# Two layers of cross-attention and a mixture of experts on eight cores: the order of the small pieces, the queries of layer 2 in fp16 passes, and loads cut into shorter runs

**Trace summary.** How to read it: one execution, slowest core, us unless ns; L and a number is a source line. 1 busy time by engine, 2 the same in 40 slices (tenths; PEclk the granted TensorE clock), 3 DMA queues, 4 the chain that set the end, 5 groups by cost and what they waited for, 6 DMA issues and landing times.

```text
span 278.7 us, 7033 instructions; the slowest of 8 cores (271.7 to 278.7 us)
## 1 busy us (share of the span) xinstructions
PE 250.0 (90%) x2758; PEld 197.3 (71%) x2758; DVE 215.1 (77%) x395; ACT 190.3 (68%) x341; POOL 143.1 (51%) x165
## 2 busy tenths in 40 slices
PE   7595979999997999998999999997998986999994
PEld 7373557778684777866877777595865765999883
DVE  4567598867878996988976877957699995359994
ACT  1446567976876678776877777847586788437683
POOL 4332821080173999768967433935894520024543
PEclk9779579999999999989989899889789999999999
DMA  7999798997999896798999999997999999100000
GB/s 170 298 325 173 140 191 123 244 182 143 178 186 210 164 197 109 146 227 162 213 196 207 179 232 145 189 204 171 160 197 215 198 150 164 31 4 2 4 2 15
DMA packets 128794, 44.90 MB, mean 161 GB/s; under 512 B 123910, under 2 KB 124410, under 8 KB 128634
## 3 DMA queue, kind: packets, MB, share of 16 engines
q1 hardware_dynamic: 124586, 36.16, 73.6%
q10 hardware_dynamic: 4176, 8.30, 11.7%
HBM read 13.56 MB, written 0.10 MB: 49 GB/s over the span
## 4 chain that ended last, share of the span: by engine, by line
PE 51%; DVE 15%; DMA 11%; issue 9%; ACT 7%; POOL 4%; SPq 1%; POOLq 0%; ACTq 0%; DVEq 0%
DVE negm L1120 7%; PE banks L662 7%; DMA pt_first<-Plo 6%; PE banks L664 6%; PE banks L683 6%; PE banks L663 6%; PE banks L685 6%; PE banks L684 6%; PE banks L619 4%; PE banks L588 4%; PE banks L628 4%; ACT prob L892 3%; DMA first_raw<-in_ctx_main 3%; POOL xrstd L467 2%; DMA wraw<-Plo 2%
## 5 line engine op out<-in xcount | busy, mean ns | idle before, releaser
L1120 DVE TENSOR_REDUCE negm<-banks 128x1 f32<-128x1444 f32 (+3 forms) x40 | 67.8, 1696 | 30.4 <-PE banks L664 30.0
L1103 DVE SCALAR_TENSOR_TENSOR Plo<-prob,rinv,Phi 128x1444 f16<-128x1444 f32 (+3 forms) x40 | 75.2, 1879 | 0.1
L892 ACT ACTIVATE prob<-banks,negm 128x1444 f32<-128x1444 f32 (+3 forms) x40 | 59.7, 1493 | 21.9 <-DVE negm L1120 17.1
L865 ACT ACTIVATE Phi<-prob,rinv 128x1444 f16<-128x1444 f32 (+3 forms) x40 | 61.1, 1528 | 11.3 <-DVE rinv L1112 11.0
L683 PE MATMUL banks<-pt_first,Xhi 128*128 128x128 f16 (+2 forms) x307 | 52.7, 221 | 3.2 <-DMA pt_first<-Plo 3.2
L662 PE MATMUL banks<-XThi,QThi 128*128 128x512 f16 (+4 forms) x134 | 49.5, 369 | 4.5 <-ACT prob L892 4.2
L684 PE MATMUL banks<-pt_first,Xhi 128*128 128x128 f16 (+2 forms) x307 | 52.6, 221 | 0.0
L685 PE MATMUL banks<-pt_first,Xlo 128*128 128x128 f16 (+2 forms) x307 | 52.5, 221 | 0.0
L664 PE MATMUL banks<-XThi,QTlo 128*128 128x512 f16 (+4 forms) x134 | 49.3, 368 | 0.0
L663 PE MATMUL banks<-XTlo,QThi 128*128 128x512 f16 (+4 forms) x134 | 49.1, 366 | 0.0
L528 POOL TENSOR_TENSOR space<-wraw,space 128x512 f16<-128x512 f32 x24 | 37.0, 1541 | 2.0
(11 more groups left out here) (158 smaller groups left out, 579.7 us busy)
## 6 DMA issues: line engine op xcount, KB each, us to landing
wraw<-in_experts ACTq DMA_DIRECT2D x24, 256.0 KB, 3.4
wraw<-in_folds SPq DMA_DIRECT2D x1, 2048.0 KB, 14.7
space<-in_ctx_T ACTq DMA_DIRECT2D x2, 722.0 KB, 6.4
wraw<-in_folds SPq DMA_DIRECT2D x2, 512.0 KB, 8.9
rest_params<-in_rest_params SPq DMA_DIRECT2D x1, 708.0 KB, 15.9
space<-in_ctx_main SPq DMA_DIRECT2D x1, 704.0 KB
first_raw<-in_ctx_main ACTq DMA_DIRECT2D x2, 256.0 KB, 6.0
pt_first<-Phi SPq DMA_TRANSPOSE x27, 4.3
```

The source lines that it names most:

```text
L865: fn(Phi[:r, h, 0:keys], prob[:r, h, 0:keys], ACT.Copy, scale=rinv[:r, h:h + 1]).then_inc(S["hi_ready"], 1)
L892: fn(out, scores_of(g), ACT.Exp, bias=negm[:r, h:h + 1], accum_out=lsum[:r, h:h + 1]).then_inc(S["exp_done"], job.parts)
L1103: v.scalar_tensor_tensor(out=Plo[:r, h, cols], in0=prob[:r, h, cols], scalar=rinv[:r, h:h + 1], in1=Phi[:r, h, cols], op0=ALU.mult, op1=AL ...
L1120: v.reduce_max(negm[:r, h:h + 1], scores_of(g), AX.XY if job.lat else AX.X, negate=True).then_inc(S["negm_ready"], 1)
```

**Old kernel.**

- median of 3 runs: 281.66 us (279.54 to 281.77)
- profiled execution: 280.68 us; span of its slowest core 278.7 us
- all cores: 271.7 to 278.7 us
- TensorE busy: 250.0 us, 90%
- VectorE busy: 215.1 us, 77%
- ScalarE busy: 190.3 us, 68%
- GpSimd busy: 143.1 us, 51%
- row maximum, VectorE L1120: 40 times, mean 1696 ns
- low half of the probabilities, VectorE L1103: 40 times, mean 1879 ns
- queue of loads and transposes from SyncE, q1: 124586 packets, 36.16 MB, 73.6% of 16 engines' span
- queue of ScalarE's loads, q10: 4176 packets, 8.30 MB, 11.7%
- transposes of probabilities: 80, median 4.1 to 4.3 us from issue to landing

**Task.**

```python
# x (16,100,128), ctx (16,1444,128); two gated layers, the second ends in 8 experts
x = x + tanh(g_xattn[0]) * perceiver_xattn(ctx, layernorm(x))     # 8 heads; keys: 1444 context rows + 100 latents
x = x + tanh(g_ffn[0]) * tanh(layernorm(x) @ W1 @ W2 @ W3 + bias)
x = x + tanh(g_xattn[1]) * xattn(layernorm(x), ctx)               # 16 heads, 1444 keys:
    # sim = ((x @ Wq.T) per head) @ ((ctx @ Wk.T) per head).T * 64**-0.5
    # out = softmax(sim) @ (ctx @ Wv.T) @ Wo.T + bo
x = x + tanh(g_ffn[1]) * moe(layernorm(x))
    # h = rmsnorm(s @ W_in.T); top 2 of 8 experts by router logits, softmax of the two
    # each expert: rmsnorm((silu(h @ Wg.T) * (h @ Wu.T)) @ Wd.T); out = rmsnorm(sum) @ W_out.T
```

**Patch.**

- Order: the second query group of batch 0 moves ahead of folds 2 and 3, the transposes X of batch 1's context move up by a step each and the small folds W behind them. The chains from O (end of an attention) to the next queries get other steps: the transposes T before a dense layer move a step behind their normalisation, and so on down the chain, batch 0's T and first queries into one step (13).
- The queries of layer 2 are computed as three fp16 passes: GpSimd splits four folds (4 to 7, now staged in `afold`, scaled by 256) into halves `Ahi` and `Alo`; ScalarE and VectorE write the latents before layer 2 as halves `hThi` and `hTlo`.
- The loads of `ctx_T` (1444 floats a row) are written as four runs of 361, those of the experts (512 floats a row) as four runs of 128.

```diff
@@ -35,6 +35,7 @@
 E, FF = 8, 512
 FT = FF // P
 WSCALE = 256.0
+ASCALE = 256.0
 FAR = -104.0
 GROUP = 4
 KW = (KT + 1) * P
...
@@ -42,7 +43,8 @@
 LATC = slice(NK, NK + NQ)
 TAIL0 = slice(KT * P, NK + NQ)
 TAIL1 = slice((KT - 1) * P, NK)
-RAW1, COLS1 = (3072, 3072 + KT * C), ((4608, 4608 + NK), (10752, 10752 + NK))
+RAW1, COLS1 = (3072, 3072 + KT * C), ((4608, 6144), (10752, 12288))
+CW = NK // 4
 NORMED = ((6144, 6144 + KT * C), (0, KT * C))
 SLOTS = 3
 BANK = 512
...
@@ -86,6 +88,7 @@
 LATENTS, PRE_FFN, PRE_L1, PRE_MOE, MOE_IN, MOE_OUT = range(6)
 PIECE_KINDS = {"O", "T", "F", "H", "R", "Y", "Q", "X", "fold", "W"}
 FIRST_FOLDS, FOLDS = 2, 12
+SPLIT_FOLDS = range(4, 8)
 
 PROLOGUE = [("T", 0, LATENTS), ("Q", 0, 0), ("T", 1, LATENTS)]
 EARLY = [[] for _ in range(STEPS)]
...
@@ -105,14 +108,15 @@
     LAST[step].extend(events)
 
 
-first(0, ("fold", 2))
-first(1, ("Q", 0, 1))
-last(1, ("fold", 3))
-first(2, ("W", 0))
-for _k in range(3):
-    first(3 + _k, ("X", 1, _k))
-last(3, ("W", 1))
-last(5, ("fold", 4))
+first(0, ("Q", 0, 1))
+first(1, ("fold", 2))
+first(2, ("fold", 3))
+last(2, ("X", 1, 0))
+first(3, ("X", 1, 1))
+first(4, ("X", 1, 2))
+last(4, ("W", 0))
+first(5, ("fold", 4))
+last(5, ("W", 1))
 first(6, ("Q", 1, 0))
 last(6, ("fold", 5))
 first(7, ("fold", 6))
...
@@ -120,29 +124,36 @@
 first(9, ("fold", 7))
 for _n, _g in ((8, 15), (9, 23), (10, 25), (11, 27)):
     first(_g, ("fold", _n))
-for _b, _q in ((0, (14, 16, 21)), (1, (22, 24, 26))):
-    _s = JOBS[_b].first + JOBS[_b].T + 3
-    first(_s, ("O", _b), ("stats", _b, PRE_FFN), ("apply", _b, PRE_FFN))
-    last(_s, ("T", _b, PRE_FFN))
-    first(_s + 1, ("F", _b))
-    last(_s + 1, ("tanh", _b), ("ffn", _b), ("stats", _b, PRE_L1))
-    early(_s + 2, ("apply", _b, PRE_L1))
-    first(_s + 2, ("T", _b, PRE_L1))
-    first(_s + 3, ("Q", B + _b, 0))
-    for _k, _g in enumerate(_q):
-        first(_g, ("Q", B + _b, _k + 1))
+_s = JOBS[0].first + JOBS[0].T + 3
+first(_s, ("O", 0), ("stats", 0, PRE_FFN), ("apply", 0, PRE_FFN))
+first(_s + 1, ("T", 0, PRE_FFN))
+last(_s + 1, ("F", 0))
+first(_s + 2, ("tanh", 0), ("ffn", 0), ("stats", 0, PRE_L1))
+early(_s + 3, ("apply", 0, PRE_L1), ("T", 0, PRE_L1))
+first(_s + 3, ("Q", 2, 0))
+for _k, _g in enumerate((14, 16, 21)):
+    first(_g, ("Q", 2, _k + 1))
+_s = JOBS[1].first + JOBS[1].T + 3
+first(_s, ("O", 1), ("stats", 1, PRE_FFN), ("apply", 1, PRE_FFN))
+first(_s + 1, ("T", 1, PRE_FFN))
+first(_s + 2, ("F", 1))
+first(_s + 3, ("tanh", 1), ("ffn", 1), ("stats", 1, PRE_L1))
+early(_s + 4, ("apply", 1, PRE_L1))
+last(_s + 4, ("T", 1, PRE_L1))
+for _k, _g in enumerate((22, 24, 26, 28)):
+    first(_g, ("Q", 3, _k))
 _s = JOBS[2].first + JOBS[2].T + 3
 first(_s, ("O", 2), ("stats", 0, PRE_MOE), ("apply", 0, PRE_MOE))
-last(_s, ("T", 0, PRE_MOE))
-first(_s + 1, ("H", 0))
-last(_s + 1, ("stats", 0, MOE_IN))
-early(_s + 2, ("apply", 0, MOE_IN))
-first(_s + 2, ("T", 0, MOE_IN))
-first(_s + 3, ("R", 0))
+first(_s + 1, ("T", 0, PRE_MOE))
+first(_s + 2, ("H", 0))
+last(_s + 2, ("stats", 0, MOE_IN))
+early(_s + 4, ("apply", 0, MOE_IN))
+first(_s + 4, ("T", 0, MOE_IN))
+first(_s + 5, ("R", 0))
 for _part in range(3):
-    last(_s + 4 + _part, ("rank", 0, _part))
-last(_s + 6, ("exps", 0, 0), ("exps", 0, 1))
-last(_s + 8, ("route", 0))
+    last(_s + 5 + _part, ("rank", 0, _part))
+last(_s + 8, ("exps", 0, 0), ("exps", 0, 1))
+last(_s + 9, ("route", 0))
 
 
 def events_of(g):
...
@@ -169,7 +180,7 @@
 
 
 PIECE = {e: n for n, e in enumerate([e for e in TIMELINE if e[0] in PIECE_KINDS])}
-SPLIT = {e: n for n, e in enumerate([e for e in TIMELINE if e[0] in ("Q", "X")])}
+SPLIT = {e: n for n, e in enumerate([e for e in TIMELINE if e[0] in ("Q", "X") or e[0] == "T" and e[2] == PRE_L1])}
 POWER = {e: n + 2 for n, e in enumerate([e for e in TIMELINE if e[0] == "stats"])}
 APPLY = {e[1:]: n + 1 for n, e in enumerate([e for e in TIMELINE if e[0] == "apply"])}
 HEADS_T = {e[1]: n for n, e in enumerate([e for e in TIMELINE if e[0] == "T" and e[2] == MOE_IN])}
...
@@ -253,7 +264,7 @@
         first_raw = sb("first_raw", [P, 4 * FT * NQ])
         raw = [w.rearrange("p (t c) -> p t c", c=C) for w in (first_raw[:, 0:KT * C], space[:, slice(*RAW1)])]
         normed = [space[:, slice(*w)].rearrange("p (t c) -> p t c", c=C) for w in NORMED]
-        cols1 = [space[:, slice(*w)] for w in COLS1]
+        cols1 = [space[:, slice(*w)].rearrange("p (n k) -> p n k", n=4)[:, :, 0:CW] for w in COLS1]
         Xhi = sb("Xhi", [P, B, KT + 1, C], F16)
         Xlo = sb("Xlo", [P, B, KT + 1, C], F16)
         XThi = sb("XThi", [P, B, KW], F16)
...
@@ -267,7 +278,10 @@
         pt_first = sb("pt_first", [P, 2, 2, KW], F16)
         ZT = sb("ZT", [P, QW])
         shifted = ZT[:, 0:B * NQ].rearrange("p (b q) -> p b q", b=B)
-        Amat = sb("Amat", [P, sum(HEADS), C])
+        Amat = sb("Amat", [P, HEADS[0], C])
+        Ahi = sb("Ahi", [P, HEADS[1], C], F16)
+        Alo = sb("Alo", [P, HEADS[1], C], F16)
+        afold = sb("afold", [P, GROUP, C])
         Mmat = sb("Mmat", [P, sum(HEADS), C])
         ident = sb("ident", [P, P])
         negm = sb("negm", [P, 2])
...
@@ -298,7 +312,7 @@
         wraw = sb("wraw", [P, 48, C])
         pt_third = wraw[:, 0:16, :].rearrange("p n c -> p (n c)").bitcast(F16)[:, 0:2 * KW].rearrange("p (h k) -> p h k", h=2)
         PThi, PTlo = ([pt_first[:, n, w, :] for n in range(2)] + [pt_third[:, w, :]] for w in range(2))
-        wstage = wraw[:, 16:32, :].rearrange("p (n f) c -> p n (f c)", n=4)
+        wstage = wraw[:, 16:32, :].rearrange("p (f n) c -> p n f c", n=4)
         wsm = sb("wsm", [P, 5, C])
         wrT = sb("wrT", [P, E])
         Wf = sb("Wf", [P, 2, C])
...
@@ -355,8 +369,12 @@
             blocks = HEADS[layer] // 2
             base = 16 * layer
             left, right = (base + 2 * blocks, base + 3 * blocks) if of_m else (base, base + blocks)
-            dst = (Mmat if of_m else Amat)[:, HEADS[0] * layer + h0:HEADS[0] * layer + h0 + 7:2, :]
-            scale = gt[:, layer:layer + 1] if of_m else DH ** -0.5
+            if of_m:
+                dst, scale = Mmat[:, HEADS[0] * layer + h0:HEADS[0] * layer + h0 + 7:2, :], gt[:, layer:layer + 1]
+            elif layer:
+                dst, scale = afold[:, :, :], DH ** -0.5 * ASCALE
+            else:
+                dst, scale = Amat[:, h0:h0 + 7:2, :], DH ** -0.5
             heads = range(h0, h0 + 8, 2)
             return dst, scale, [(half(wraw[:, left + h // 2, :], h), half(wraw[:, right + h // 2, :], h)) for h in heads]
 
...
@@ -498,8 +516,10 @@
                 pool.wait_ge(S[f"columns_in{b}"], 16)
                 pool.wait_ge(S["score_ready"], PART[JOBS[b].first + JOBS[b].T])
                 pool.wait_ge(S[f"rows_turned{b}"], 32)
-                plink(g_.tensor_copy(XThi[:, b, half_k], cols1[b][:, half_k]))
-                last = g_.tensor_tensor(XTlo[:, b, half_k], cols1[b][:, half_k], XThi[:, b, half_k], ALU.subtract)
+                src = cols1[b][:, 2 * k:2 * k + 2, :]
+                hi, lo = (w[:, b, half_k].rearrange("p (n k) -> p n k", n=2) for w in (XThi, XTlo))
+                plink(g_.tensor_copy(hi, src))
+                last = g_.tensor_tensor(lo, src, hi, ALU.subtract)
                 if k:
                     plink(last)
                     last = tail_copies(b, TAIL1)
...
@@ -523,18 +543,29 @@
                 elif n == 18:
                     pool.wait_ge(S["xt_split"], 4)
                 pool.wait_ge(S[f"wstage_{s}"], 16 * (n // 4 + 1))
-                plink(g_.tensor_scalar(wstage[:, s, :], wstage[:, s, :], WSCALE, 1.0, ALU.mult, ALU.mult))
-                plink(g_.tensor_copy(wThi[:, e, k, :], wstage[:, s, :]))
-                g_.tensor_tensor(wTlo[:, e, k, :], wstage[:, s, :], wThi[:, e, k, :],
-                                 ALU.subtract).then_inc(S["w_split"], 1)
+                src = wstage[:, s, :, :]
+                hi, lo = (w[:, e, k, :].rearrange("p (f c) -> p f c", c=P) for w in (wThi, wTlo))
+                plink(g_.tensor_scalar(src, src, WSCALE, 1.0, ALU.mult, ALU.mult))
+                plink(g_.tensor_copy(hi, src))
+                g_.tensor_tensor(lo, src, hi, ALU.subtract).then_inc(S["w_split"], 1)
 
             def h_lo(b):
                 pool.wait_ge(S["piece_done"], PIECE["T", b, MOE_IN] + 1)
                 g_.tensor_tensor(hTlo[:, b * NQ:(b + 1) * NQ], latT(b), hThi[:, b * NQ:(b + 1) * NQ],
                                  ALU.subtract).then_inc(S["h_split"], 1)
 
+            def a_split(n):
+
+                h0 = (n - SPLIT_FOLDS.start) // 2 * 8 + n % 2
+                heads = slice(h0, h0 + 7, 2)
+                pool.wait_ge(S["piece_done"], PIECE["fold", n] + 1)
+                plink(g_.tensor_copy(Ahi[:, heads, :], afold[:, :, :]))
+                g_.tensor_tensor(Alo[:, heads, :], afold[:, :, :], Ahi[:, heads, :], ALU.subtract).then_inc(S["a_split"], 1)
+
             def event(e):
-                if e[0] == "stats":
```

(51 more changed lines are left out.)

**Effect.** The kernel now needs 1.4% less time.

| | before | after |
|---|---|---|
| median of the timed runs | 281.31 us (279.54 to 281.77, 4 runs) | 275.73 us (275.47 to 276.68, 4 runs) |
| ratio | | 0.9863 (95% interval 0.9815 to 0.9911) |
| profiled execution, all cores | 271.7 to 278.7 us | 270.1 to 273.6 us |

What follows compares the result with a forecast made beforehand. TensorE, busy for 90% of the span, was taken to bound the kernel, with VectorE nearest second. 281.7 - 2.5 (queries) - 3 (chains) - 1 (start) gave 275.2, rounded up to 275.5 us, range 271.5 to 280 us.

Steps and rivals of the forecast that it cites:

- 2.5 us from the queries: Layer 2 queries: eight groups in fp16 passes save 0.42 us each, 3.4 us, counted as 2.5 with VectorE close behind.
- 3 us from the chains: Chains between layers: most of 5.3 us of TensorE waits removed, against about 1 us of new waiting; 3 us net.
- 1 us from the start: First tiles: second query group ahead of the fold mostly removes a 1.9 us wait for its residual; counted 1 us.
- A term counted as nothing, the shorter runs: Loads: shorter runs may let transposes through a little earlier; TensorE's waits are mostly 1 us or less; counted nothing.
- a step between producer and transpose: Chains between layers: removes most of 5.3 us that TensorE waits for centred rows and the expert input's normalised rows.
- The sharing of step 13 by transpose and first queries: Batch 0's chain: a ScalarE copy and a VectorE residual between the two cost about 1 us of new waiting.
- The wait of 1.9 us for the residual: Start: TensorE's wait for the second query group's residual before the next fold should mostly fall away; 1 us counted.
- The reason considered for the slower side: DMA near full: fourfold load packets slow every transpose, forty tiles give all back, about 284 us; slower by over 1% 0.07.

**Why the prediction came out right, and which of its terms did not.**

A "step to tile N" is the time between the starts of the row maxima of tiles N-1 and N, and all steps, waits and landings are means over the eight cores unless a core is named. "The whole" is the kernel after.

**The cause.** The kernel gained 1.4% (ratio 0.9863) because three parts of the change meet: the later steps of the two late chains (batch 1's, and the one to the experts' input), the fp16 queries and the shorter runs. Every combination was measured:

| order | queries of layer 2 | loads | time to before (95% interval) |
|---|---|---|---|
| new | fp32 | long runs | 0.9935 (0.9873 to 0.9996) |
| before | fp16 | long runs | 1.004 (0.9981 to 1.0099) |
| before | fp32 | short runs | 0.999 (0.9915 to 1.0064) |
| new | fp16 | long runs | 0.9915 (0.9884 to 0.9946) |
| new | fp32 | short runs | 0.9979 (0.994 to 1.0018) |
| before | fp16 | short runs | 1.0045 (0.9963 to 1.0127) |
| new | fp16 | short runs | 0.9863 (0.9815 to 0.9911), again 0.9839 (0.98 to 0.9879) |
| only the late chains new | fp32 | long runs | 1.0011 (0.994 to 1.0082) |
| only the late chains new | fp16 | short runs | 0.9785 (0.9694 to 0.9875) |

Without the new order nothing gains. With it, the queries give 4.4 us when the runs are short (278.72 us without them, 274.28 with, on one chip) and nothing that can be told apart when they are long (0.9935 and 0.9915). With order and queries in place the shorter runs give 2.4 us (276.68 beside 274.28). With only the two late chains reordered the gain is not smaller, so nothing shows that the early pieces or batch 0's chain carry any of it.

**Total and direction: right, but by terms that do not add, and so in part by luck.** The forecast was 275.5 us, made up of 2.5 us from the queries, 3 us from the chains and 1 us from the start; it measured 275.73. The three were summed as if each were there by itself, and that step failed. By themselves the queries gave nothing (1.004), the late chains nothing (1.001), the whole order 0.65% (0.9935). A term counted as nothing, the shorter runs, is worth 2.4 us in the whole, and a term counted as 1 us, the start, gave none.

**What a part alone runs into.** TensorE waits for transposed probabilities when it comes to a tile's values. Between tiles 31 and 39, us:

| kernel | waits for transposes, tiles 31 to 39 | all waits, tiles 31 to 39 | tiles 31 to 39 | tile 39 to the end |
|---|---|---|---|---|
| before | 2.6 | 5.1 | 37.7 | 51.6 |
| shorter runs alone | 3.7 | 6.1 | 38.4 | 52.1 |
| fp16 queries alone | 4.1 | 6.5 | 39.5 | 51.5 |
| late chains alone | 5.2 | 5.2 | 37.5 | 52.2 |
| order alone | 5.0 | 5.0 | 37.2 | 52.4 |
| whole, fp32 queries | 5.2 | 5.2 | 37.3 | 52.3 |
| whole, long runs | 4.4 | 5.4 | 37.6 | 50.9 |
| whole | 1.9 | 4.3 | 36.4 | 50.8 |
| whole, taken again | 3.2 | 4.7 | 36.5 | 51.1 |
| whole, only the late chains reordered | 3.3 | 4.7 | 36.5 | 51.3 |

The stretched chain takes out the wait for `xq` (the centred or normalised rows that a transpose reads), 2.2 us before, and TensorE then arrives at the values of later tiles before the transposes are there: with fp32 queries it waits 2.4 to 2.6 us longer for them than before, so that the sum of its waits stays at 5.0 to 5.2 us. With fp16 queries and short runs the waits for transposes are 1.9 to 3.3 us. Few transposes make the difference. With the new order and fp32 queries in short runs the low halves of tiles 30 and 33 land after 6.4 and 6.6 us and cost TensorE 2.4 and 2.8 us; in the whole on the same chip they land after 5.6 and 5.8 us and cost 0.7 and 0.2 us. The mean landing of all low halves, 4.79 and 4.85 us, hides this. In both kernels a load of the experts is issued 0.1 to 0.3 us behind each of these transposes. Why they land 0.8 us earlier in the one kernel, and how much of the rest comes from when they are issued against when they are needed, was not isolated.

Between the whole with fp32 queries and the whole, on one chip, the mean spans differ by 3.3 us: nothing before tile 14, 1.5 us between tiles 14 and 31, where the groups are computed, and 2.0 us behind tile 31, where no group is. This last part cannot be the queries' own time. In it the waits for transposes are shorter by 1.9 us up to tile 39 and by 1.0 us behind it, but other waits (for ScalarE's copy `ZT` and for `xq`) take 1.4 us of the first back, and the mean granted clock is higher, 0.99 instead of 0.97 up to tile 39 and 0.98 instead of 0.97 behind it. How much each of these gives is not settled.

In the old order the fp16 queries lose their saving to the same kind of wait: with the queries alone changed, the steps to tiles 24 and 36 take 6.5 and 6.7 us instead of 5.5 and 5.1, and TensorE waits in them 1.5 and 3.0 us for the low halves of tiles 20 and 32, which land after 6.5 and 6.7 us with a load of the experts issued 0.3 to 0.5 us behind them. The kernel before waits there none and 1.6 us. That the same tiles meet a load in this way in the old order and others in the new one is what the traces show; no run moved the loads alone.

**The queries.** The sum took 0.97 us for a group in fp32 and 0.55 us for its twelve fp16 passes, so 0.42 us a group and 3.4 us for eight. The 0.97 us was the dearest case at full granted clock: with the new order and fp32 queries, six of the eight groups of core 0 hold TensorE for 0.87 us and two for 0.97. The fp16 groups hold it for 0.53 and 0.54. That is 0.34 us for six groups and 0.43 for two, 2.9 us in all by these rows. The steps to tiles 15 and 17 took 0.32 and 0.35 us less in the whole, and 0.20 and 0.42 with the queries alone changed. The steps to tiles 15, 17, 23, 25 and 27, which hold a group each, take together 21.9 us in the kernel with only the late chains reordered and 23.6 us in the one with the new order and fp32 queries, 1.7 us for five groups. The 2.5 us counted was too small for what the queries are worth in the whole (4.4 us) and too large for what they are worth alone.

**The late chains.** That a step between producer and transpose removes most of the wait was right: waits for `xq` fell from 6.7 to 3.2 us, and the steps to tiles 19 and 32 fell by 2.06 and 1.86 us. The pieces moved out of these steps make others longer (to tile 21 by 1.0 us, to tiles 34, 37 and 38 by 0.4 to 0.9), so what is left is 0.8 us between tiles 18 and 21 and 1.3 us between tiles 31 and 39 in the whole. With the late chains alone reordered nothing is left of it in the time: the steps to tiles 34 and 37 grew to 5.7 and 6.3 us, with waits of 1.8 and 3.0 us for the low halves of tiles 30 and 33 in them.

**Batch 0's chain.** The sharing of step 13 by transpose and first queries was priced at about 1 us of new waiting, against the one wait of 2.0 us that batch 0's chain had. It measured a small loss: on the slowest core two waits of 1.04 and 0.94 us, and a granted clock of 0.60 over the four microseconds behind them, where before it was 1.00. The first query group then takes up to 0.98 us, as long as in fp32. Tiles 12 to 14 take 17.94 us instead of 17.50; the five profiles with this chain in the new order have 17.5 to 17.9 us, the six with it as before 17.2 to 17.7.

**The start.** The wait of 1.9 us for the residual did go, and tile 2 began 1.75 us earlier; step 3 took 1.6 us more, and tile 6 began at 54.0 us in both kernels. The 1 us counted gave none. The failed step was to take a wait that vanished for time gained: the fold and the transposes of batch 1's context had only moved into the next steps.

**The shorter runs.** They were counted as nothing. Alone that is so (0.999); in the whole they are worth 2.4 us (276.68 us with long runs beside 274.28). The reason considered for the slower side was that four times the packets slow every transpose by some tenths of a microsecond and forty tiles give it all back. Its first half happened, its second did not: with the shorter runs alone the median landing of the low halves rose from 4.2 to 4.7 us, and TensorE's waits for transposes from 6.6 to 8.8 us, yet the time stayed. The clearest gain sits in one place: tile 29's transposed low half, with a load of the experts issued 0.94 us behind it. With long runs it landed after 6.5 to 6.7 us and held TensorE for 1.8 to 2.0 us on every core; with short runs on the same chip it landed after 5.7 to 6.0 us on five cores, which waited 1.0 to 1.3 us, and after 4.3 us on three, which did not wait. The step to tile 33 is 1.4 us shorter, 1.2 us of it this wait. Why the same distance gives two landing times is not known, and where the rest of the 2.4 us lies was not found. The edit also makes GpSimd read the staged loads in four pieces; its effect was not separated from that of the runs. The Trainium skill, "DMA: Bandwidth & Descriptors", section "Issuing engines are not separate DMA queues", says that DMAs issued from SyncE and ScalarE run on the same 16 engines and interleave. The traces agree: between 90 and 240 us a transpose of a low half lands in 4.1 us (whole) with no experts' load issued from 4 us before to 5 us behind it, and in 5.6 us when one is issued within 0.7 us behind it.

**What to carry to other kernels.**

When a wait on the busiest engine is scheduled away, ask which producer it will meet next, here the transposes, and try the change together with those that shorten the work between or move the transfers: parts measured one by one gave 0.65%, nothing and nothing here, and together 1.4 to 1.6%. The reverse also helps: take each part out of the finished whole, since that also finds the parts (here the early pieces and batch 0's chain) that gave nothing. A vanished wait is no gain until a later tile starts earlier. A mean over all transfers says little when TensorE waits for a few of them; look at those. And price a step from several of its instances: the first group of queries was the dearest of eight.

**What the runs showed of the hardware.**

- A DMA transpose of 128 x 1444 fp16 values takes 4.1 to 4.3 us to land, in the mean of each kernel, with no load of the experts near it, and 5.1 to 6.0 us with a 256 KB load issued within 0.7 us behind it. Landings over 5.5 us between 90 and 240 us, of some 230 for low halves: 36 before, 73 after.
- Cutting 2048-byte runs into four of 512 bytes raised the packets of the queue from 4176 to 14160. Its share of DMA time was 10.9 to 12.7% in the kernels with long runs and 11.6 to 13.0% in those with short ones. A load of the experts landed in 4.3 us instead of 3.4 with the shorter runs alone (medians over all cores).
- One fp32 group of four 128x128 by 128x100 products holds TensorE for 0.87 to 0.97 us at full granted clock, twelve fp16 passes hold it for 0.53 us, and for up to 0.98 us where the granted clock is 0.50 behind a wait, as in step 13.
